# Bias product over all 128 rows, and the gate work placed between the terms of the output projection and in the first expert slots

## What was changed

The bias product takes all 128 rows instead of 40: the column that picks the expert has one at the expert's upper row and one at its lower row (rows 64 up instead of 32 up), and zeros elsewhere. The three terms of a tile's output projection are issued apart, with the gate products of an earlier tile, the gathered logits and the ranks between them; the projection has three PSUM banks in turn instead of four. The gate work of the last two tiles stands in the first slots: the last logits follow slot 2, and the last ranks slot 4 (slot 1 before). On VectorE the choice of experts is in two halves and, like the placing of rows, stands ahead of a tile's residual sum; the first list of slots is made two tiles earlier, and its second part behind the loop. The load of the first experts' upper parts waits for the last sums of the attention as well.

```diff
@@ -86,7 +86,7 @@
...
 
-    BLO = 32
+    BLO = 64
     BROWS = BLO + E
@@ -124,8 +124,8 @@
...
         pad_row = sb("pad_row", [P, W])
-        my_expert = sb("my_expert", [BROWS, 1])
-        bias_row = sb("bias_row", [BROWS, 2], F32R)
+        my_expert = sb("my_expert", [P, 1])
+        bias_row = sb("bias_row", [P, 2], F32R)
         ident = sb("ident", [P, P])
@@ -180,14 +180,14 @@
...
         scratch_sb = sb("scratch", [P, CH])
-        be_hl_sb = sb("be_hl", [BROWS, D], F32R)
+        be_hl_sb = sb("be_hl", [P, D], F32R)
         scratch, be_hl = scratch_sb[:, :], be_hl_sb[:, :]
...
         pair_done = scratch[:, 0:(NS - S1) * 2 * E].rearrange("p (s e) -> p s e", e=2 * E)
-        be_raw = bo_sb[0:BROWS, :]
+        be_raw = bo_sb[:, :]
 
@@ -361,6 +361,10 @@
...
 
+        WO_BANKS, LG_BANK = (5, 2, 3), 4
+        GT_BANKS = [n % 2 for n in range(NKT - 2)] + [2, 3]
+
@@ -700,6 +704,7 @@
...
             sp.wait_ge(pv_done, PRING // REP + NKT * N)
+            sp.wait_ge(recb_dma, 16 * REP * N)
             for e in range(2):
@@ -847,13 +852,13 @@
...
                     act.wait_ge(o_norm, N)
-                act.activation(xgT[g % 2], bank[:, g % 2, :].rearrange("p (k s) -> p k s", k=KD),
+                act.activation(xgT[g % 2], bank[:, GT_BANKS[g], :].rearrange("p (k s) -> p k s", k=KD),
                                ACT.Copy).then_inc(gt_evac, 1)
...
                 act.wait_ge(o_lo, 2 + N)
-                act.activation(lgT[:, :], bank[:, 6, :], ACT.Copy).then_inc(lgT_ready, 1)
+                act.activation(lgT[:, :], bank[:, LG_BANK, :], ACT.Copy).then_inc(lgT_ready, 1)
 
@@ -870,11 +875,11 @@
...
             act.wait_ge(pv_done, PRING // REP + NKT * N)
-            for n in range(NKT + 4):
-                if 3 <= n < NKT + 3:
+            for n in range(NKT + 2):
+                if n >= 3:
                     gate_evac(n - 3)
-                if n >= 7 and n % TT == 3:
-                    logits_evac(n // TT - 1)
+                if n >= 6 and n % TT == 2:
+                    logits_evac((n - 6) // TT)
                 if 1 <= n <= NKT:
@@ -912,6 +917,10 @@
...
                     normalise_slots(S1)
+                if s == 0:
+                    gate_evac(NKT - 1)
+                if s == 1:
+                    logits_evac(NC - 1)
 
@@ -1113,7 +1122,7 @@
...
                 for k in range(KD):
-                    mm = pe.transpose(bank[:, g % 2, k * P:(k + 1) * P], xg[g % 2][:, k * P:(k + 1) * P], ident[:, :])
+                    mm = pe.transpose(bank[:, GT_BANKS[g], k * P:(k + 1) * P], xg[g % 2][:, k * P:(k + 1) * P], ident[:, :])
                 mm.then_inc(gt_full, 1)
@@ -1123,7 +1132,7 @@
...
                 for d in range(KD):
-                    mm = pe.matmul(bank[32 * d:32 * d + 32, 6, t * P:(t + 1) * P], wg_sb[:, d, :], xgT[g % 2][:, d, :],
+                    mm = pe.matmul(bank[32 * d:32 * d + 32, LG_BANK, t * P:(t + 1) * P], wg_sb[:, d, :], xgT[g % 2][:, d, :],
                                    start=True, stop=True)
@@ -1139,14 +1148,17 @@
...
 
-            def attention_tile(n):
-
+            def attention_tile(n, term):
                 c, q = n // TT, slice(n % TT * P, (n % TT + 1) * P)
-                pe.wait_ge(at_dma[c % 2], 32 * (c // 2 + 1))
-                pe.wait_ge(x2_ready, n + 1)
-                product(bank[:, 2 + n % 4, :],
-                        [lambda k: at_hl[c % 2][0][:, k, q], lambda k: at_hl[c % 2][1][:, k, q]],
-                        [lambda k: wo_hi[:, k, :], lambda k: wo_lo[:, k, :]]).then_inc(wo_full, 1)
+                if term == 0:
+                    pe.wait_ge(at_dma[c % 2], 32 * (c // 2 + 1))
+                    pe.wait_ge(x2_ready, n + 1)
+                part, w = [(0, wo_hi), (1, wo_hi), (0, wo_lo)][term]
+                for k in range(KD):
+                    mm = pe.matmul(bank[:, WO_BANKS[n % 3], :], at_hl[c % 2][part][:, k, q], w[:, k, :],
+                                   start=(term == 0 and k == 0), stop=(term == 2 and k == KD - 1))
+                if term == 2:
+                    mm.then_inc(wo_full, 1)
 
@@ -1169,18 +1181,20 @@
...
             pe.wait_ge(wc_dma, 16 * (2 + E))
-            for n in range(NKT + 3):
-                if n < NKT:
-                    attention_tile(n)
+            for n in range(NKT):
+                attention_tile(n, 0)
                 if n >= 3:
                     gate_logits(n - 3)
-                if 2 <= n < NKT + 2:
+                attention_tile(n, 1)
+                if n >= 6 and n % TT == 2:
+                    logits_back((n - 6) // TT)
+                attention_tile(n, 2)
+                if n >= 7 and n % TT == 3:
+                    ranks((n - 7) // TT)
+                if n >= 2:
                     gate_transpose(n - 2)
-                if n >= 7 and n % TT == 3:
-                    logits_back(n // TT - 1)
-                if n >= 9 and n % TT == 1:
-                    ranks(n // TT - 2)
-            logits_back(NC - 1)
+            gate_logits(NKT - 3)
+            gate_transpose(NKT - 2)
 
@@ -1201,13 +1215,21 @@
...
                 pe.wait_ge(bias_chosen, n + 1)
-                pe.matmul(bank[:, b, :], bias_row[:, b2:b2 + 1].to_broadcast([BROWS, P]), be_hl, start=True, stop=False)
+                pe.matmul(bank[:, b, :], bias_row[:, b2:b2 + 1].to_broadcast([P, P]), be_hl, start=True, stop=False)
                 product(bank[:, b, :], [lambda k: x2T_hi[:, b2, k, :], lambda k: x2T_lo[:, b2, k, :]],
...
                          lambda k: we_lo[:, bass.ds(expert, 1), k, :].squeeze(1)], first=False).then_inc(y_full, 1)
+                if s == 0:
+                    gate_logits(NKT - 2)
+                    gate_transpose(NKT - 1)
                 if s == 1:
+                    gate_logits(NKT - 1)
+                if s == 2:
+                    logits_back(NC - 1)
+                if s == 4:
                     ranks(NC - 1)
 
+            pe.wait_ge(x2_ready, 3 + NKT)
             pe.wait_ge(elo_ready, E * KD)
@@ -1224,7 +1246,7 @@
...
             for s, n in ((pv_done, PRING // REP), (m_done, 2), (neg_ready, 1),
-                         (shift_dma, 1), (o_lo, 2), (o_ready, 1), (x2_ready, 4),
+                         (shift_dma, 1), (o_lo, 2), (o_ready, 1), (x2_ready, 3),
                          (gt_evac, 2), (xt_evac, 2), (y_evac, SR)):
@@ -1342,10 +1364,10 @@
...
                 dve.wait_ge(xb_ready, n + 1)
-                dve.tensor_tensor(tile, bank[:, 2 + n % 4, :], tile, ALU.add).then_inc(x2_ready, 1)
+                dve.tensor_tensor(tile, bank[:, WO_BANKS[n % 3], :], tile, ALU.add).then_inc(x2_ready, 1)
 
             def statistics(n):
-                dve.wait_ge(x2_ready, 4 + n + 1)
+                dve.wait_ge(x2_ready, 3 + n + 1)
                 dve.bn_stats(stats2[:, :], x2_all[:, n, 0:D]).then_inc(stats_ready, 1)
@@ -1367,12 +1389,15 @@
...
 
-            def choose_experts(k):
+            def choose_first(k):
                 tiles = slice(k * TT, (k + 1) * TT)
...
+
+            def choose_second(k):
+                tiles = slice(k * TT, (k + 1) * TT)
                 choose(logits2[:, :, :], 1, top[:, 2, :, :])
@@ -1424,6 +1449,9 @@
...
 
+            def full_tiles_taken():
+
+                of = tiles_of[:, 0, :]
                 link(dve.tensor_tensor(tiles_of[:, 1, :], of, tiles_of[:, 3, :], ALU.subtract))
@@ -1475,21 +1503,24 @@
...
             for n in range(NKT):
+                if n >= 6 and n % TT == 2:
+                    choose_first((n - 6) // TT)
+                    choose_second((n - 6) // TT)
+                if n >= 8 and n % TT == 0:
+                    place_rows(n // TT - 2)
                 residual_add(n)
...
                 scaling(n)
-                if n >= 7 and n % TT == 3:
-                    choose_experts(n // TT - 1)
-                if n >= 9 and n % TT == 1:
-                    place_rows(n // TT - 2)
                 if n == TT:
                     biases_zero()
-                if n == TT * EARLY_C + 2:
+                if n == TT * EARLY_C + 1:
                     biases_split()
-                if n == TT * EARLY_C + 6:
+                if n == TT * EARLY_C + 4:
                     full_tiles()
+            place_rows(NC - 2)
+            full_tiles_taken()
 
@@ -1525,7 +1556,7 @@
...
             def choose_bias(s):
-                dve.tensor_tensor(bias_row[:, s % 2:s % 2 + 1], expert_f[0:BROWS, 0, s:s + 1], my_expert[:, :],
+                dve.tensor_tensor(bias_row[:, s % 2:s % 2 + 1], expert_f[:, 0, s:s + 1], my_expert[:, :],
                                   ALU.is_equal).then_inc(bias_chosen, 1)
@@ -1536,8 +1567,6 @@
...
 
-            place_rows(NC - 2)
-            choose_experts(NC - 1)
             dve.wait_ge(list_ready, 1)
@@ -1545,11 +1574,18 @@
...
                 slot_step(s)
-                if s == 1:
+                if s == 2:
+                    choose_first(NC - 1)
+                if s == 3:
+                    choose_second(NC - 1)
```

(10 more changed lines are left out.)

## The computation

```python
x = x + attention(layernorm(x), Wq, bq, Wk, bk, Wv, bv, Wo, bo)   # 32 heads, 8 KV heads, d_k 16

def ffn(x, gate_w, expert_w, expert_b):                           # 8 experts of 512 x 512
    gate_logits = xf @ gate_w.T
    top_vals, top_idx = jax.lax.top_k(gate_logits, 2)
    w = jax.nn.softmax(top_vals, axis=-1)
    y_all = jnp.einsum('td,eod->teo', xf, expert_w) + expert_b[None, :, :]
    y_sel = jnp.take_along_axis(y_all, top_idx[:, :, None], axis=1)
    return jnp.sum(y_sel * w[:, :, None], axis=1)

x = x + ffn(layernorm(x), gate_w, expert_w, expert_b)
```

## Where the time went without the edit

| | us |
|---|---|
| median of 3 executions (lowest, highest) | 1724.81 (1723.51, 1729.19) |
| profiled execution: its time, its span | 1722.2, 1720.4 |
| TensorE busy, VectorE busy, ScalarE busy | 1646.2, 1421.8, 1286.5 |
| the last output projection ends (from the span's start) | 1516.0 |
| slot 0: bias product starts | 1538.5 |
| last chunk's ranks end on TensorE | 1549.9 |
| last scatter of rows issued on GpSimd | 1566.6 |
| the last slot's products end | 1696.9 |

### Profiler output for the unedited kernel

One profiled execution on the slowest core, in us unless ns is written; L12 is line 12 of the kernel. 1 busy time (PEld: TensorE's weight loads), 2 busy tenths in 40 slices (PEclk: granted clock), 3 DMA queues, 4 the chain that ended last, 5 costly groups with the idle time before them and its releaser, 6 DMA issues.

```text
span 1720.4 us, 38275 instructions
## 1 busy us (share of the span) xinstructions
PE 1646.2 (96%) x13793; PEld 796.8 (46%) x13794; DVE 1421.8 (83%) x1694; ACT 1286.5 (75%) x2417; POOL 564.5 (33%) x828
## 2 busy tenths in 40 slices
PE   6999999999999999999999999999999998979994
PEld 3533444444444444444444444444444444757773
DVE  4388999999999999999999999999999941655455
ACT  3226888888888888888888888888888896434551
POOL 3121233333333333333333333333333444434221
PEclk9999999999999999999999999999999999979997
DMA  7434345423243323233223233322322143665466
GB/s 204 104 111 118 49 109 123 91 67 91 67 93 73 95 67 85 67 91 85 68 68 91 69 71 91 100 71 67 91 67 36 42 139 116 228 213 167 140 215 221
DMA packets 86838, 179.03 MB, mean 104 GB/s; under 512 B 20206, under 2 KB 24318, under 8 KB 85936
## 3 DMA queue, kind: packets, MB, share of 16 engines
q1 hardware_dynamic: 50464, 87.22, 21.6%
q0 software_dynamic: 34656, 88.26, 16.5%
q10 hardware_dynamic: 1584, 1.57, 0.3%
HBM read 91.14 MB, written 86.23 MB: 103 GB/s over the span
## 4 chain that ended last, share of the span: by engine, by line
PE 90%; DMA 3%; ACT 2%; issue 2%; POOL 2%; DVE 1%; SPq 1%; ACTq 0%; DVEq 0%; POOLq 0%
PE bank L1017 33%; PE bank L978 25%; PE bank L1007 15%; PE bank L1103 8%; PE bank L948 5%; ACT o_acc L810 1%; PE bank L1204 1%; PE bank L969 1%; PE bank L1190 1%; DMA sums<-o_acc 1%; DMA x_all<-in_L_attn_x 1%; PE bank L1116 0%; SPq L693 0%; PE bank L988 0%; DMA scratch<-y_rows 0%
## 5 line engine op out<-in xcount | busy, mean ns | idle before, releaser
L1282 DVE TENSOR_REDUCE max_kc<-bank 128x1 f32<-128x1024 f32 x1024 | 1243.0, 1222 | 65.2 <-PE bank L978 49.9
L833 ACT ACTIVATE arena_p<-bank 128x512 f32<-128x512 f32 x2048 | 1109.9, 595 | 160.3 <-PE bank L1007 124.6
L1017 PE MATMUL bank<-arena_p,v_cur 128*32 128x256 f32 x8192 | 654.3, 391 | 10.6 <-ACT o_acc L810 10.6
L978 PE MATMUL bank<-k_st,q_st 48*128 48x512 f32 x2048 | 511.7, 497 | 0.8 <-ACT qf L780 0.8
L1007 PE MATMUL bank<-q_st,k_st 50*128 50x512 f32 x2048 | 440.0, 404 | 0.8 <-ACT arena_p L833 0.8
L978 PEld LDWEIGHTS bank<-k_st,q_st 48*128 48x128 f32 x2048 | 190.6, 183 | 429.0 <-issue 399.0
L1007 PEld LDWEIGHTS bank<-q_st,k_st 50*128 50x128 f32 x2048 | 294.6, 185 | 32.8 <-ACT arena_p L833 19.8
L1017 PEld LDWEIGHTS bank<-arena_p,v_cur 128*32 128x32 f32 x8192 | 162.5, 108 | 296.1 <-issue 154.6
L479 POOL DMA_DIRECT2D sums<-o_acc x128 | 64.8, 513 | 340.9 <-ACT o_acc L810 335.8
L948 PE MATMUL bank<-xT,arena_p 128*128 128x512 f32 x160 | 85.4, 648 | 6.1 <-DMA arena_p<-in_L_attn_bv 4.0
L903 ACT ACTIVATE ys<-bank,gate 128x512 f32<-128x512 f32 x39 | 26.8, 687 | 84.4 <-PE bank L1103 84.4
(11 more groups left out here) (193 smaller groups left out, 990.3 us busy)
## 6 DMA issues: line engine op xcount, KB each, us to landing
slots_x<-pad_row POOLq DMA_DIRECT2D x27, 1295.0 KB, 5.9
q_st<-q_parts SPq DMA_DIRECT2D x192, 128.0 KB, 4.5
xs<-slots_x SPq DMA_DIRECT2D x39, 259.0 KB, 2.8
q_parts<-parts SPq DMA_DIRECT2D x16, 512.0 KB, 3.3
we_raw<-in_L_ffn_expert_w POOLq DMA_DIRECT2D x8, 1024.0 KB, 6.3
at_parts<-o_hl POOLq DMA_DIRECT2D x128, 64.0 KB, 2.3
we_his<-o_hl POOLq DMA_DIRECT2D x32, 256.0 KB, 2.4
we_hi<-we_his SPq DMA_DIRECT2D x8, 1024.0 KB, 11.2
```

What stands on the lines that cost most here:

```text
L833: act.activation(probs[:, u % PRING, :], bank[:, ring_bank(("score", u)), :], ACT.Exp, scale=SCALE).then_inc(p_ready, 1)
L978: return pe.matmul(bank[:, 2 + 2 * (m % 2) + q, :], q_st[r:r + CROW, j % SLOTS, h, qt * P:(qt + 1) * P], k_st[r:r + CROW, key_slot(j // NC ...
L1017: mm = pe.matmul(bank[32 * h:32 * h + 32, 6, half], v_cur[:, kt, :], probs[:, (REP * kt + h) % PRING, half], start=(kt == 0 and part == 0) ...
L1282: dve.reduce_max(max_kc[:, m:m + 1], bank[:, 2 + 2 * (m % 2):4 + 2 * (m % 2), :].rearrange("p a s -> p (a s)"), AX.X).then_inc(m_done, 1)
```

## Forecast, written ahead of the run

TensorE was taken to set the time, except where its first expert slots wait for rows. From 1724.8 us, less 9.3 for the bias product, plus 4 at the start, came 1719.5; it said 1719, within 1711 to 1727.

## Timing with the edit

About level: a run takes 0.21% less time than it did.

| | us |
|---|---|
| before, median of 20 executions (lowest, highest) | 1725.93 (1723.39, 1729.76) |
| after, median of 20 executions (lowest, highest) | 1723.23 (1719.95, 1729.14) |
| ratio, with its 95% interval | 0.9979 (0.9972 to 0.9987) |
| profiled execution after: its time, its span | 1721.14, 1719.2 |

The change makes the kernel faster by 0.21%, 3.6 us: a difference that is measured, but within 0.3%, and smaller than forecast.

The account below looks back on a forecast made before the run.

Parts of the forecast that it names:

- the gain of the bias product: Expert slots 9 to 38: 128 rows cut a slot from 3.84 to 3.53 us, 9.3 us gained over 30 slots.
- the loss at the start of the slots: Slots 0 to 9: 8 us won at slot 0 are lost waiting for the scatter, and 4 us more.
- The bias product and its seams: Around each slot's 40-row product: TensorE's pipeline drains when the row count changes, costing about 0.31 us a slot.
- The two steps that it counted: In a steady slot: transposes to bias product, 0.53 us, and bias product to first expert product, 0.42; savings 0.12 and 0.19.
- slot 0 at 1530: First slot: starts near 1530 instead of 1538.51, as the last chunk's gates move into slots 0 to 4.
- the late ranks: Last ranks, behind slot 4 instead of 1, end at 1554 and release the last scatter; slot 9's transposes start at 1579.
- the last expert's load: Before slot 0: this load was to limit the slot's start, estimated near 1530.

## Looking back

### Why the time moved less than forecast, and what the forecast got right

Forecast were 1719 us within 1711 to 1727, with a faster kernel likelier (0.52) than the same time (0.40); measured were 1723.2 us, inside the range, and a gain of 0.21%, ratio 0.9979 (0.9972 to 0.9987). That the time came so near is partly luck: the forecast took 9.3 us for the gain of the bias product and 4 us for the loss at the start of the slots, where the bias product alone gained 14 us and the rest of the change took back about 10 of them, and the two misses offset each other.

**Main cause.** Two things of about the same size work against each other. The bias product over all 128 rows alone took the kernel from 1728.1 to 1714.2 us (ratio 0.9918, 14 us). The new order of the projection's stage, with gate products, gathered logits and ranks between the terms and one tile earlier, costs 9 us: with only that order put back, and rows, banks and tail as changed, the kernel took 1715.1 us (0.9926), where the whole change has 0.9979. That order makes TensorE wait 11.3 us in the stage, where it waits 2.2 us with the old one, and run part of it at half the clock. The two leave 5 us of gain; measured are 3.6 us (0.21%), and the rest lies within the intervals.

**The bias product and its seams: right mechanism, sized too small.** The forecast read from the trace that a 40-row product between 128-row ones costs an extra 0.31 us a slot, and 9.3 us over 30 slots. The extra is 0.40 us: a slot fell from 3.84 to 3.44 us, 12 us over 30 slots. The two steps that it counted, from the transposes to the first expert product, fell by 0.27 us (0.95 to 0.68). What it left out is the group behind the bias product, which fell by 0.11 us, from 1.03 to 0.92; the other 0.02 us lie in the groups behind. The weight loads show 0.17 us idle ("issue") before the 40-row weights and 0.24 us behind them, and neither with 128 rows. The gate products, over 32 columns, have such gaps too, 0.37 us before their weights and 0.20 us behind. The Trainium skill, TensorEngine Tiling (Array Packing), section Key Properties, says that changing the tiling mode drains TensorE; if 40 rows or 32 columns are a mode of their own, it should cost at both of their borders, and the traces agree with that.

**The start of the slots: the total was sized too small, because one step was wrong.** The forecast had slot 0 at 1530 and only the late ranks as a loss, 4 us net. Slot 0 began at 1540.4. The projection, taken as unchanged, ended at 1530.9 instead of 1516.0, since TensorE waited 11.3 us in it (4.5 us before), and the load of slot 0's rows stands behind the last product of the projection. The timeline row "PE L1135 ... [4.49 <-ACT rec_b L855]" is the longest of these waits. The change leaves one term of four products, about 1 us, between a tile's transposes and the gate products that need ScalarE's copy of the earlier ones; ScalarE runs in order, and any delay ahead of that copy is TensorE's at once. With the old order, where all three terms of a tile, 2.8 us, stand between, TensorE waited 2.2 us, the projection took 63 us instead of 84, and slot 0 began at 1531.0. So the forecast's 1530 came about in a kernel with the old order, and not in the changed one. What limited slot 0 there was not the last expert's load, as forecast: the projection ended at 1512.5, and the slot's load waited for the second chunk's scattered rows, which landed at 1523.0.

**A wait costs more than its length.** After the 4.49 us wait a group of four took 2.08 us instead of 1.09, and the granted clock over 1500 to 1530 was 0.68 of full speed: part of the time at 1.2 GHz, part at 2.4. So the waits are 9 us longer than with the old order and the stage is 21 us longer, and most of the other 12 us is, by estimate, the low clock: over the whole stage it was 0.88 of full speed (1.00 with the old order), and 0.12 of 84 us is 10 us.

**The late ranks: named as the loss, but without a net loss that can be measured.** With rows and tail changed but the stage in the old order the ratio is 0.9926 (0.9909 to 0.9942); with the rows alone it is 0.9918 (0.9901 to 0.9934). Slot 0 began 10 us earlier (1531.0 against 1540.9), the ranks ended 4 us later (1555.0 against 1551.1), and slot 9's bias product came at 1587.4 and 1587.2. Moving the last chunk's gates into the slots wins at slot 0 and loses it again by slot 9, as the forecast had it in kind. Undoing the tail in the changed kernel gave 0.9961: with the long projection the new tail may cost some 3 us (0.9979 less 0.9961), but the intervals overlap at their edges (0.9972 to 0.9987, 0.9949 to 0.9974).

**Which engine's order it is.** Putting only VectorE's choice behind the statistics again left the ratio at 0.9969 and the projection's end at 1532.8; TensorE waited 10.7 us in it, 4.8 of them for the choice. Putting only TensorE's gate products, gathered logits and ranks behind the terms gave 0.9964, and moved the wait to the gathered logits, 9.0 us before L1147. Only the old order on all three engines, with the logits and ranks a tile later, brought the stage back; which parts of it are needed was not tried. Three banks instead of four cost nothing (0.9993, 0.9984 to 1.0003).

**What stays open.** In the projection of six of the eight traces, ScalarE or VectorE, idle, took up results of TensorE only 2.0 to 5.5 us after the end of the row that made them, during a series of GpSimd's scatters or just behind it. The other two are the execution of the kernel before, which took 1722.2 us against a median of 1725.9, and that with VectorE's choice alone put back. What delays them no run here shows, nor how often it happens. They made the short hand-overs dear: both long waits of the changed kernel, 2.99 and 4.49 us, are such places, with ScalarE idle 4.48 and 5.75 us for something the profile can't name. They are not the whole cause. With the old order such a copy came 2.7 us late and TensorE waited 0.58 us for it; and with VectorE's choice alone put back, without them, TensorE waited 10.7 us in the stage all the same. How much of the 9 us would be left without these delays was not measured. The upper parts' later load was not tried by itself; it was also in the kernel with 0.9926.

### What to carry to other kernels

Give every product in a dense stream of TensorE the same row count, even if the added rows are zeros: here it was worth 0.40 us per odd product, more than the product itself (0.23 us). Work that another engine feeds should stand behind the hand-over by as much as that engine can be late, not by as little as its mean time allows: placing the gate products between the terms cut that distance from 2.8 to 1 us, and the stage's new order cost 9 us. And before a single profiled execution is taken as the baseline of a stage, hold its time against the median: a quick one can lack waits that the others have.

### What the runs showed of the hardware

TensorE's results can be taken up late by other engines though TensorE's own rows run on. In the changed kernel VectorE took up the gathered logits 3.2 us after the row of their products ended, though it was idle (timeline; last bracket: idle time before, and its releaser):

```profile
1491.05 0.95 PE L1147 MATMUL bank<-quarters,o_acc 128*128 128x8 f32 x8
...
1494.25 0.97 POOL L565 DMA_INDIRECT slots_x<-x_all,slot_i  x1 [0.30 <-issue]
1495.15 0.19 DVE L1386 TENSOR_REDUCE top<-bank 128x4 f32<-128x32 f32 x1 [2.65 <-remote]
...
1496.66 0.60 ACT L855 ACTIVATE v_cur<-bank 128x512 f32<-128x512 f32 x1 [4.48 <-remote]
...
1518.61 0.60 ACT L855 ACTIVATE rec_b<-bank 128x512 f32<-128x512 f32 x1 [5.75 <-remote]
```

ScalarE's copy of transposes whose row ends at 1493.5 came 3.2 us after it as well, and the last row shown 4.8 us after its transposes, which end at 1513.8. All three lie at the end of a series of eight scatters (L565), which end at 1495.2 and 1517.1; in all six traces with such delays, each of more than 2.5 us ended within 2 us of the eighth scatter's end. The delays are not in every series: the kernel before, in its profiled execution, read the logits 0.7 us after their row in the midst of one. The Trainium skill, Perfetto Trace Analysis, section Summary: the profiler window per engine type, says that TensorE's reported end is an estimate and that the time a semaphore takes is hidden. These rows fit that, but do not show in which of the two the 3.2 us lie; usual here is 0.7 us from the row's end to the reader, by the kernel before.
